# Two attentions of a decoder: masks added on TensorE, maxima taken from PSUM, tick tables moved up by one

## The chip, the cores and the metric

One Trainium2 chip; the same program runs on 8 cores, each on 16 of the 128 sequences, and no core waits for another. The metric is device microseconds of the slowest core.

## What is computed

A decoder of two layers on x of shape (128, 64, 128): 64 tokens of width 128 in each sequence. Cut to what matters here:

```python
# layer 0
x = x + attn0(ln(x))      # 16 heads of 8: softmax(q k^T / sqrt(8) + 0.3 * log(sigmoid_mask + 1e-6)) v, then Wo
x = x + scan(ln(x), ctx)  # q * running sum of ctx * ctx with a decay of 0.9
x = x + experts0(ln(x))   # 8 experts and a shared one
# layer 1
x = x + attn1(ln(x))      # latent: lat = h @ basis.T (64 wide), lt_h = lat @ M_h for 16 heads
                          # softmax(where(causal, lt_h lat^T / 8, -inf)) v, then o_w
x = x + attn_ctx(ln(x))   # 16 heads of 64 over the context, plus a gated feed-forward
x = x + experts1(ln(x))   # 8 experts
```

The first attention adds one mask for all sequences, made of sines of the two positions. The latent attention adds the causal one.

## The kernel before

A core holds its 1024 tokens as NT = 8 tiles of 128, two sequences in each. In both attentions the scores of a tile are 128 rows (the tokens) by 1024 columns (16 heads by 64 keys) and fill two PSUM banks; there is one such pair for the scores (`s_ps`) and one for turned weights (`pt_ps`).

The order is written out by hand. Each engine has a table of its own, `at_ticks(engine, (start, count, function), ...)`: in tick t it calls, in the order of the list, every function with start <= t < start + count, for the tile t - start. Engines meet through semaphores alone, so a tick is no barrier: an engine runs ahead until a wait stops it, and what stands behind the wait in its own list stops too.

The steps of a tile i in the first attention, with the lines of the second layer's latent attention behind the slash:

1. TensorE `scores` (L512 / `quarters` L1245), tick i, when the score banks are free (`added_bias`).
2. VectorE `add_bias`, tick i: scores from PSUM plus the mask into SBUF (L752 / L1671), which frees the banks, then the maximum of each head and row (L754 / L1673).
3. GpSimd `shift`, tick i: subtracts the maximum in SBUF (L400 / L1306).
4. ScalarE `exponentials` (L960 / L1877), tick i + 1.
5. TensorE `turn_weights` (L536 / L1434) and ScalarE's copy `evacuate_weights` (L965 / L1882), tick i + 2.
6. TensorE `weigh_values` (L547 / L1445), tick i + 3.
7. VectorE `normalise`, TensorE `turn_outputs` (L568 / L1462), ScalarE `evacuate_outputs` (L978 / L1886), TensorE `project_outputs` (L574 / L1467), VectorE `residual`, tick i + 4.
8. The next norms, GpSimd and ScalarE (L184), and in the first layer VectorE's scan (`cross`), ticks i + 4 to i + 6.
9. TensorE `turn_front` (L583, tick i + 7) / `turn_again` (L1502, tick i + 6), ScalarE `front` (L983, L984 / L1909, L1910) and GpSimd's split of it into two parts.

In ScalarE's lists of before, `evacuate_outputs` and `evacuate_weights` stand ahead of `front`; in the first layer `exponentials` stand ahead of both, and in the second one directly behind them. `turn_front` and `turn_again` stand near the end of TensorE's lists.

Three kinds of fill-in products (`stay_busy`, L519 / L1352) multiply a constant into a bank that is free: `busy_before_turn` in both layers, `busy_after_scores` in the first.

The experts of the first layer start at tick BODY = 11 with `hidden_products` (L43 to L45, three products for one in two parts). In the second layer the attention over the context starts at tick WIDE = 11 with `scores_wide` (again L1245), and its experts at tick 22. Between the latent tiles stand the questions of the latent heads (`ask_latent`, L1392, ticks 2 to 5), copied out by ScalarE and VectorE (`queries`, L1872 / L1664), the context (L1476 to L1491), and the questions of the wide heads (`ask`, L43 to L45 on kept_w, ticks 8 to 10). VectorE prepares the first mask with one multiplication by 0.3 (`scale_mask`, L735).

Of the kernel before, what the change touches and what calls it, by code (L numbers as in the profile page):

```python
# [16 lines left out]
P = 128  # L17
TILE = 2 * S
NT = TOK // TILE
ST = 512  # L20
# [169 lines left out]
def first_layer(nc, io, kept, early):  # L190
# [4 lines left out]
    with phase(nc, "one") as (sb, ps, sem, sems, open_block):  # L195
# [46 lines left out]

        up = sb("up", [P, UP_RING, 4, P])
# [32 lines left out]
        warm_set, warmed, bound_ready, factors_ready, mask_done, bias_ready, xn_dve = sems(  # L276
            "warm_set", "warmed", "bound_ready", "factors_ready", "mask_done", "bias_ready", "xn_dve")
# [4 lines left out]
        s_done, added_bias, topped, shifted_ready, e_ready, pt_done, pt_ready, o_done, inverted, out_ready = sems(  # L282
            "s_done", "added_bias", "topped", "shifted_ready", "e_ready", "pt_done", "pt_ready", "o_done", "inverted", "out_ready")
# [14 lines left out]
        apart_pool, apart_dve, idle_set = sems("apart_pool", "apart_dve", "idle_set")  # L298
# [7 lines left out]
        BODY, LATER, ADD_LATER = 11, 3, 4  # L306
# [39 lines left out]
        def _(sp):  # L346
# [5 lines left out]
            sp.dma_start(kept.latent_w[:, :], io["latent_w"][:, :]).then_inc(latent_in, 16)  # L352
            for dst, src in ((r_memory[:, :], io["ctxT"][:, :]), (decay[:, :], io["decay"][:, :])):
                sp.dma_start(dst, src).then_inc(ctx_in, 16)
# [19 lines left out]
        def _(pool):  # L374
# [4 lines left out]
            pool.memset(kept.idle[:, :].bitcast(F32), 1.0).then_inc(idle_set, 1)  # L379
# [7 lines left out]
            norm_invert_first(pool)  # L387
            norm_invert(pool, 1)
# [7 lines left out]

            def shift(i):
                pool.wait_ge(topped, i + 1)
                apart(pool, apart_pool)
                pool.tensor_tensor(by_head(scored[:, i % 2, :]), by_head(scored[:, i % 2, :]),  # L400
                                   top[:, i % 2, :, None].broadcast_to([P, H, S]), ALU.subtract).then_inc(shifted_ready, 1)
# [44 lines left out]
            def combine(k):  # L446
                at = sum(len(steps) for steps in COMBINED[:k])
                if k == 0:
                    pool.wait_ge(latent_in, 16)
                for n, step_of in enumerate(COMBINED[k]):  # L450
                    if at + n:
# [4 lines left out]
            at_ticks(pool, (7 + JT - 1, 1, lambda _: part_rows(JT - 1)), (6, NT, lambda i: expert_invert(pool, i)),  # L456
                     (2, 1, lambda _: spread_keys(1)), (0, NT, shift),
# [6 lines left out]
        def _(pe):  # L464
# [51 lines left out]
            def stay_busy(into, count):  # L516

                for _ in range(count):
                    pe.matmul(bank[:, into, :], kept.idle[:, :], kept.idle[:, None, :].broadcast_to([P, 4, P]), start=True, stop=True)  # L519
# [1615 lines left out]
```

## Time and profile before

| | us |
|---|---|
| median of 3 runs | 389.9 (388.98 to 390.89) |
| the profiled execution | 392.02 |
| its span, slowest core (core 0) | 390.2 |
| spans of cores 0 to 3 | 390.2, 389.5, 386.1, 383.5 |
| spans of cores 4 to 7 | 387.9, 383.3, 388.0, 384.4 |

| engine, core 0 | busy us | share | instructions |
|---|---|---|---|
| PE (TensorE products) | 344.2 | 88% | 3627 |
| PEld (its weight loads) | 270.2 | 69% | 3627 |
| DVE (VectorE) | 273.0 | 70% | 598 |
| ACT (ScalarE) | 219.5 | 56% | 415 |
| POOL (GpSimd) | 166.6 | 43% | 236 |

In the rows below, times are microseconds unless a column says ns; a row of the trace names line, engine, operation, what it writes `<-` what it reads, and in brackets how long the engine had been idle before it and what ended that. PEclk is the granted TensorE clock as a share of 2.4 GHz.

### The profile page before, as it was taken

What the parts mean: (1) busy time and instruction counts of PE and PEld (TensorE: products, weight loads), DVE (VectorE), ACT (ScalarE), POOL (GpSimd) and SP (SyncE); (2) the same over time, 40 slices, a digit from 0 to 9 for tenths busy, and PEclk for the clock granted to TensorE, in tenths of its full rate; (3) what the DMA queues carried; (4) which work ended last, traced back from release to release, by engine and by line L of the source; (5) the groups of instructions that cost most, each with busy time, mean ns of one, the idle gap of its engine ahead of it and who ended that gap; (6) DMA issues with size and microseconds to landing.
All of it is one profiled execution on the core that took longest, in us unless ns stands there. A gap on an engine that the chain in (4) does not pass through costs nothing. (4 is left out here: it accounts for less than half of the span.)

```text
span 390.2 us, 9426 instructions; the slowest of 8 cores (383.3 to 390.2 us)
## 1 busy us (share of the span) xinstructions
PE 344.2 (88%) x3627; PEld 270.2 (69%) x3627; DVE 273.0 (70%) x598; ACT 219.5 (56%) x415; POOL 166.6 (43%) x236
## 2 busy tenths in 40 slices
PE   2787979987998999958889988799999999999994
PEld 0344657775886788635677876776777788988884
DVE  4687895659979987548998348959853368565554
ACT  3967655347887679744566854426666454222220
POOL 4439798332633445427955434728932220000000
PEclk9996995899999999998999999899999999999999
DMA  7600000410000000039000003000302010000000
GB/s 183 227 2 1 3 2 2 141 37 3 0 3 0 1 2 1 3 100 279 7 2 3 2 2 111 3 0 4 109 2 55 0 55 1 3 0 29 0 2 28
DMA packets 4670, 13.70 MB, mean 35 GB/s; under 512 B 1289, under 2 KB 1426, under 8 KB 4370
## 3 DMA queue, kind: packets, MB, share of 16 engines
q1 hardware_dynamic: 4626, 13.10, 11.0%
q8 instruction: 29, 0.48, 0.5%
q14 instruction: 15, 0.12, 0.1%
HBM read 12.57 MB, written 0.52 MB: 34 GB/s over the span
## 5 line engine op out<-in xcount | busy, mean ns | idle before, releaser
L1970 ACT ACTIVATE kept_qT<-two_bank 128x512 f32<-128x512 f32 x32 | 19.0, 597 | 45.5 <-PE two_bank L45 45.4
L1803 DVE TENSOR_TENSOR kept_qT<-two_bank,kept_qT 128x512 f32<-128x512 f32 x32 | 21.8, 690 | 21.9 <-PE two_bank L45 19.8
L429 POOL TENSOR_TENSOR kept_x<-one_key_memory,kept_x 128x512 f32<-128x512 f32 x18 | 25.3, 1406 | 26.6 <-ACT one_key_memory L1029 24.5
L43 PE MATMUL one_bank<-kept_xnT_high,one_up_high 128*128 128x512 f32 x72 | 29.7, 412 | 5.5 <-DVE one_key_memory L841 5.3
L841 DVE SCALAR_TENSOR_TENSOR one_key_memory<-one_bank,one_up_b,one_key_memory 128x512 f32<-128x512 f32 x36 | 26.0, 746 | 8.8 <-ACT one_key_memory L1007 8.4
L1628 PEld LDWEIGHTS two_bank<-two_key_memory,kept_qT 128*128 128x128 f32 x256 | 30.6, 192 | 1.4 <-issue 0.3
L1628 PE MATMUL two_bank<-two_key_memory,kept_qT 128*128 128x128 f32 x256 | 31.2, 275 | 0.2 <-DVE kept_x L1816 0.2
L1007 ACT ACTIVATE one_key_memory<-one_bank,one_up_b 128x512 f32<-128x512 f32 x36 | 24.4, 693 | 12.0 <-PE one_bank L45 9.1
L45 PE MATMUL one_bank<-kept_xnT_high,one_up_low 128*128 128x512 f32 x72 | 28.2, 392 | 0.0
L44 PE MATMUL one_bank<-kept_xnT_low,one_up_high 128*128 128x512 f32 x72 | 28.1, 391 | 0.0
L43 PE MATMUL two_bank<-kept_xnT_high,two_up_high 128*128 128x512 f32 x64 | 26.6, 415 | 0.0
L45 PE MATMUL two_bank<-kept_xnT_high,two_up_low 128*128 128x512 f32 x64 | 25.2, 393 | 0.0
L44 PE MATMUL two_bank<-kept_xnT_low,two_up_high 128*128 128x512 f32 x64 | 25.0, 391 | 0.0
L1029 ACT ACTIVATE one_key_memory<-one_bank,one_cw 128x128 f32<-128x128 f32 x64 | 18.2, 375 | 5.8 <-PE one_bank L639 5.6
L1306 POOL TENSOR_TENSOR two_scored<-two_scored,two_top 128x1024 f32<-128x1024 f32 x8 | 15.2, 1903 | 11.8 <-DVE two_top L1673 11.6
L43 PEld LDWEIGHTS one_bank<-kept_xnT_high,one_up_high 128*128 128x128 f32 x72 | 13.5, 188 | 9.2 <-issue 6.8
L639 PEld LDWEIGHTS one_bank<-one_down_memory,one_key_memory 128*128 128x128 f32 x144 | 18.0, 191 | 2.5 <-issue 0.8
L400 POOL TENSOR_TENSOR early_scored<-early_scored,one_top 128x1024 f32<-128x1024 f32 x8 | 15.3, 1916 | 10.2 <-DVE one_top L754 10.0
L1338 POOL TENSOR_TENSOR two_e<-two_e,two_inv 128x1024 f32<-128x1024 f32 x8 | 15.2, 1905 | 10.3 <-DVE two_inv L1743 10.3
L519 PE MATMUL one_bank<-kept_idle 128*128 128x512 f32 x56 | 19.4, 477 | 0.0
L1331 POOL TENSOR_TENSOR two_scored<-two_scored,two_top 128x1024 f32<-128x1024 f32 x8 | 15.2, 1905 | 9.4 <-DVE two_top L1736 9.2
L1816 DVE SCALAR_TENSOR_TENSOR kept_x<-two_bank,two_cw,kept_x 128x128 f32<-128x128 f32 x64 | 17.9, 342 | 1.9 <-PE two_bank L1628 1.6
(327 smaller groups left out, 939.8 us busy)
## 6 DMA issues: line engine op xcount, KB each, us to landing
one_up<-in_up SPq DMA_DIRECT2D x3, 768.0 KB, 8.7
two_ao_memory<-in_up SPq DMA_DIRECT2D x4, 512.0 KB, 4.8
two_wout<-in_xout SPq DMA_DIRECT2D x1, 1024.0 KB, 12.5
two_key_memory<-in_down SPq DMA_DIRECT2D x1, 1024.0 KB, 5.9
kept_latent_w<-in_latent_w SPq DMA_DIRECT2D x1, 576.0 KB, 8.3
one_down_memory<-in_down SPq DMA_DIRECT2D x1, 576.0 KB, 5.2
kept_x<-in_x SPq DMA_DIRECT2D x2, 256.0 KB, 5.8
one_r_memory<-in_ctxT SPq DMA_DIRECT2D x1, 512.0 KB, 8.5
```

The costliest lines, as they stand in the source:

```text
L43: pe.matmul(out, w_high, m_high, start=True, stop=False)
L44: pe.matmul(out, w_high, m_low, start=False, stop=False)
L45: return pe.matmul(out, w_low, m_high, start=False, stop=True)
L429: pool.tensor_tensor(rows, weighed[:, n % RING], rows, ALU.add).then_inc(added, 1)
L519: pe.matmul(bank[:, into, :], kept.idle[:, :], kept.idle[:, None, :].broadcast_to([P, 4, P]), start=True, stop=True)
L639: last = pe.matmul(bank[:, EXPERT_BANK + n % 2, at], hidden[:, m % R, at], down[:, y, :], start=True, stop=True)
L841: dve.scalar_tensor_tensor(out=prod[:, m % R, hf, :], in0=bank[:, H_BANK + 2 * hf + 1, :], scalar=up_b[:, ei, 2 * hf + 1:2 * hf + 2], in1= ...
L1007: act.activation(first[:, m % R, hf, :], bank[:, H_BANK + 2 * hf, :], ACT.Identity, bias=up_b[:, ei, 2 * hf:2 * hf + 1]).then_inc(first_re ...
L1029: last = act.activation(weighed[:, n % RING, j, :], product[:, j, :], ACT.Copy, scale=cw[:, s * JT + j, y:y + 1])
L1628: last = pe.matmul(bank[:, EXPERT_BANK + m % 2, at], hidden[:, m % RING, c, at], down[:, m % E, c, :], start=(c == 0), stop=(c == 1))
L1803: dve.tensor_tensor(hidden[:, m % RING, hf, :], bank[:, H_BANK + 2 * hf + 1, :], first[:, m % RING, hf, :], ALU.mult)\
L1970: act.activation(first[:, m % RING, hf, :], bank[:, H_BANK + 2 * hf, :], ACT.Silu).then_inc(first_ready, 1)
```

## The change

- The masks come onto the scores by TensorE. In the first layer `scores` adds two F32R parts of the mask through an identity (`kept.same`), two products of 512 columns for each half, four a tile. In the second one a causal table (0 or -2^100, 64 columns, broadcast over the heads) goes into the banks first, two products a tile, and the quarters accumulate on it.
- VectorE's `shift` takes the maximum from PSUM and subtracts from PSUM into SBUF; the score banks are free when that ends (`shifted_ready`). GpSimd's `shift` and VectorE's addition are gone.
- The first mask is parted once: ScalarE writes the high part (times 0.3, rounded to F32R), VectorE the rest; `scale_mask` is gone.
- All tables of both attentions start one tick earlier from the turning of the weights on, and so do BODY, WIDE, the questions, the context and the feed-forward.
- In ScalarE's lists `evacuate_weights` stands behind `front` and the norms, last in the tick; in the second layer `exponentials` stand first.
- The fill-in products before the turn are gone in the first layer, and two instead of three in five ticks of the second; those after the scores stand in two ticks instead of three.
- The causal table comes by a small load behind `latent_w`, and GpSimd copies the identity and the table once each. In the second layer the values and the bias row use other banks, and the four questions at ticks 8, 9 and 10 (2, 2 and 4) are now four at each of ticks 8 and 9.

The diff, cut to its core (first layer, then second):

```diff
-        BODY, LATER, ADD_LATER = 11, 3, 4
+        BODY, LATER, ADD_LATER = 10, 3, 4
...
+            sp.dma_start(kept.seen[:, :], io["causal"][:, :]).then_inc(latent_in, 16)
...
+            pool.wait_ge(project_in, 16)
+            pool.tensor_copy(kept.same[:, :], ident).then_inc(same_set, 1)
...
-            def shift(i):
-                pool.wait_ge(topped, i + 1)
-                apart(pool, apart_pool)
-                pool.tensor_tensor(by_head(scored[:, i % 2, :]), by_head(scored[:, i % 2, :]),
-                                   top[:, i % 2, :, None].broadcast_to([P, H, S]), ALU.subtract).then_inc(shifted_ready, 1)
...
+                wait(pe, shifted_ready, i)
...
+                if i == 0:
+                    pe.wait_ge(mask_parted_low, 1)
+                for hf in range(2):
+                    columns = slice(hf * ST, (hf + 1) * ST)
+                    pe.matmul(s_ps[:, columns], kept.same[:, :], mask_high[:, columns], start=False, stop=False)
+                    last = pe.matmul(s_ps[:, columns], kept.same[:, :], mask_low[:, columns], start=False, stop=True)
...
-                     (3, NT - 1, lambda k: busy_before_turn(k + 1)),
-                     (4, JT, turn_outputs), (2, NT, turn_weights), (4 + JT, JT, lambda k: turn_outputs(JT + k)),
-                     (4, NT, project_outputs), (3, NT, weigh_values), *late(7, turn_front), (2, 2, turn_context),
+                     (BODY, 2 * EX, hidden_products), (NT, BODY - NT, busy_after_scores),
+                     (3, JT, turn_outputs), (1, NT, turn_weights), (3 + JT, JT, lambda k: turn_outputs(JT + k)),
+                     (3, NT, project_outputs), (2, NT, weigh_values), *late(6, turn_front), (2, 2, turn_context),
...
+            def part_mask():
+                dve.wait_ge(mask_parted_high, 1)
+                dve.scalar_tensor_tensor(out=mask_low[:, :], in0=bias[:, :], scalar=0.3, in1=mask_high[:, :].bitcast(F32),
+                                         op0=ALU.mult, op1=ALU.subtract).then_inc(mask_parted_low, 1)
...
-            def add_bias(i):
+            def shift(i):
                 dve.wait_ge(s_done, i + 1)
-                if i == 0:
-                    dve.wait_ge(bias_ready, 1)
+                dve.tensor_reduce(top[:, i % 2, :], by_head(s_ps), axis=AX.X, op=ALU.max).then_inc(topped, 1)
+                dve.wait_ge(topped, i + 1)
                 wait(dve, e_ready, i - 1)
-                dve.tensor_tensor(scored[:, i % 2, :], s_ps, bias[:, :], ALU.add).then_inc(added_bias, 1)
-                dve.wait_ge(added_bias, i + 1)
-                dve.tensor_reduce(top[:, i % 2, :], by_head(scored[:, i % 2, :]), axis=AX.X, op=ALU.max).then_inc(topped, 1)
+                dve.tensor_tensor(by_head(scored[:, i % 2, :]), by_head(s_ps), top[:, i % 2, :, None].broadcast_to([P, H, S]), ALU.subtract)\
+                    .then_inc(shifted_ready, 1)
...
-                     (4, NT, evacuate_outputs), (2, NT, evacuate_weights), (NT, 1, lambda _: exponentials(NT - 1)),
-                     (2, 1, lambda _: spread_keys(1)), (0, 2, square_context), (2, 2, evacuate_context), *late(7, front),
-                     (3, UP_RING, part_up), (BODY + 1, EX - UP_RING, lambda k: part_up(UP_RING + k)), (5, NT, normalise_cross),
-                     *late(6, normalise_front), *each(LOGITS[1:], lambda _: route_exponentials(1), 1), *each(MIX, evacuate_mix),
+                     (0, 1, lambda _: keys(1)), (0, 2, values), (1, NT, exponentials), (1, 1, lambda _: queries(1)),
+                     (3, NT, evacuate_outputs),
+                     (2, 1, lambda _: spread_keys(1)), (0, 2, square_context), (2, 2, evacuate_context), *late(6, front),
+                     (3, UP_RING, part_up), (BODY + 1, EX - UP_RING, lambda k: part_up(UP_RING + k)), (4, NT, normalise_cross),
+                     *late(5, normalise_front), (1, NT, evacuate_weights), *each(LOGITS[1:], lambda _: route_exponentials(1), 1), *each(MIX, evacuate_mix),
...
-        WIDE, BODY, LATER = 11, 22, 2
+        WIDE, BODY, LATER = 10, 21, 2
...
+                wait(pe, shifted_ready, i)
+                for hf in range(2):
+                    pe.matmul(s_ps[:, hf * ST:(hf + 1) * ST], kept.same[:, :], kept.causal[:, None, :].broadcast_to([P, HP, S]), start=True, stop=False)
+                quarters(pe, i, keys_all, start=False).then_inc(s_done, 1)
...
-                     (WIDE + 7, NT, turn_last), (3, 5, lambda k: busy_before_turn(k + 1)),
-                     (4, JT, turn_outputs), (2, NT, turn_weights),
-                     (4 + JT, JT, lambda k: turn_outputs(JT + k)), (4, NT, project_outputs), (3, NT, weigh_values),
-                     (6, NT, turn_again), *each(CONTEXT, turn_context), *each(CONTEXT, context_keys, 1),
+                     (WIDE + 7, NT, turn_last), (2, 5, lambda k: busy_before_turn(k + 1)),
+                     (3, JT, turn_outputs), (1, NT, turn_weights),
+                     (3 + JT, JT, lambda k: turn_outputs(JT + k)), (3, NT, project_outputs), (2, NT, weigh_values),
+                     (5, NT, turn_again), *each(CONTEXT, turn_context), *each(CONTEXT, context_keys, 1),
...
-            at_ticks(dve, (4, NT - 1, normalise), *asks(queries, BY_DVE, 1)[1][:2], (WIDE + 6, NT, residual_wide), (WIDE + 2, NT, sums),
-                     (0, NT, add_bias), (WIDE, NT, mask_scores), (4, NT, residual),
+            at_ticks(dve, (3, NT - 1, normalise), *asks(queries, BY_DVE, 1)[1][:1], (WIDE + 6, NT, residual_wide), (WIDE + 2, NT, sums),
+                     (0, NT, shift), (WIDE, NT, mask_scores), (3, NT, residual),
                      (0, 2, values), *asks(queries, BY_DVE)[0], (1, 2, measure_context), (2, 2, normalise_context),
...
-                     (4, NT, evacuate_outputs), (2, NT, evacuate_weights), (1, NT, exponentials), (WIDE + 3, NT, evacuate_wide),
-                     (6, NT, front), (WIDE + 7, NT, last_front), *asks(queries, BY_ACT)[2], *feeds(tangents),
-                     (4, 1, part_weights), (6, 1, part_w1), (WIDE + 4, NT, outputs_wide), (5, NT, normalise_again),
+                     (1, NT, exponentials), (3, NT, evacuate_outputs), (WIDE + 3, NT, evacuate_wide),
+                     (5, NT, front), (WIDE + 7, NT, last_front), *asks(queries, BY_ACT)[2], *feeds(tangents),
+                     (4, 1, part_weights), (6, 1, part_w1), (WIDE + 4, NT, outputs_wide), (4, NT, normalise_again), (1, NT, evacuate_weights),
```

## Rows read from the trace of the kernel before

**Rows 1.** Head line of the page: the span.
```profile
span 390.2 us, 9426 instructions; the slowest of 8 cores (383.3 to 390.2 us)
```
**Rows 2.** Groups of lines, core 0, then core 5 (two): ns min/median/max, first, last start.
```profile
L512 PE MATMUL one_bank<-one_key_memory,early_q_all x64: 589/640/1111, 18.2 to 52.4; 64*64 64x512 f32 x64
...
L43 PE MATMUL one_bank<-kept_xnT_high,one_up_high x72: 387/389/500, 79.9 to 156.0; 128*128 128x512 f32 x72
...
L1245 PE MATMUL two_bank<-kept_keys,kept_qT x512: 218/218/313, 170.8 to 211.3; 64*64 64x64 f32 x171
...
L1245 PE MATMUL two_bank<-two_key_memory,kept_qT x512: 218/218/267, 234.3 to 276.0; 64*64 64x64 f32 x171
...
L512 PE MATMUL one_bank<-one_key_memory,early_q_all x64: 589/640/1057, 18.0 to 51.9; 64*64 64x512 f32 x64
...
L43 PE MATMUL one_bank<-kept_xnT_high,one_up_high x72: 387/389/500, 73.6 to 149.6; 128*128 128x512 f32 x72
```
**Rows 3.** Windows, cores 0 and 5: us, PE PEld DVE ACT POOL, PEclk, DMA, GB/s.
```profile
60.00:70.00 10.00, 9.63 (x57) 7.69 (x56) 5.92 (x19) 5.33 (x13) 6.95 (x13) 0.50 0.01 2
...
60.00:70.00 10.00, 8.29 (x98) 6.52 (x96) 8.56 (x27) 6.85 (x16) 8.66 (x18) 1.00 0.25 78
```
**Rows 4.** Timeline of core 0 at a stall: start, duration, engine, line [idle before].
```profile
55.96 1.06 ACT L960 ACTIVATE early_e<-early_scored 128x1024 f32<-128x1024 f32 x1 [1.40 <-POOL early_scored L400]
...
57.23 0.30 PEld L574 LDWEIGHTS one_bank<-one_project_w,early_angle_memory 128*128 128x128 f32 x2 [2.24 <-ACT early_angle_memory L978]
```
**Rows 5.** Groups of four lines, core 0, VectorE and GpSimd around the scores (ns).
```profile
L752 DVE TENSOR_TENSOR early_scored<-one_bank,early_bias x8: 1192/1225/1227, 19.3 to 56.6; 128x1024 f32<-128x1024 f32 x8
...
L754 DVE TENSOR_REDUCE one_top<-early_scored x8: 1220/1220/1220, 20.6 to 57.9; 128x16 f32<-128x1024 f32 x8
...
L400 POOL TENSOR_TENSOR early_scored<-early_scored,one_top x8: 1902/1904/1969, 22.0 to 59.7; 128x1024 f32<-128x1024 f32 x8
...
L735 DVE TENSOR_SCALAR early_bias<-early_bias x1: 673/673/673, 18.0 to 18.0; 128x1024 f32<-128x1024 f32 x1
```
**Rows 6.** Timeline: three fill-in products (core 5), an addition out of SBUF (core 0).
```profile
47.78 0.96 PE L519 MATMUL one_bank<-kept_idle 128*128 128x512 f32 x3
...
223.86 1.19 DVE L1702 TENSOR_TENSOR two_w_low<-two_oT_memory,two_w_high 128x1024 fp32r<-128x1024 f32 x1
```
**Rows 7.** Timeline of core 5 in the first attention, one turn_front to the next.
```profile
58.18 0.33 PE L583 MATMUL one_bank<-one_project_w,one_r_memory 128*128 128x128 f32 x1
...
58.55 0.28 ACT L983 ACTIVATE kept_xnT_high<-one_bank 128x128 fp32r<-128x128 f32 x1 [0.96 <-PE one_bank L583]
...
59.28 1.03 PE L536 MATMUL one_bank<-one_project_w,early_e 128*128 128x128 f32 x8
...
59.79 0.48 ACT L184 ACTIVATE one_r_memory<-kept_x,one_eln_shift,one_eln_rstd 128x128 f32<-128x128 f32 x1
...
62.25 0.33 PE L583 MATMUL one_bank<-one_project_w,one_r_memory 128*128 128x128 f32 x1
```
**Rows 8.** Timeline of core 0 in the latent attention, one turn_again to the next.
```profile
210.44 1.06 ACT L1924 ACTIVATE two_w_high<-two_oT_memory 128x1024 fp32r<-128x1024 f32 x1
...
218.92 0.33 PE L1502 MATMUL two_bank<-kept_weights,kept_xn 128*128 128x128 f32 x1
...
219.29 0.46 ACT L1909 ACTIVATE kept_xnT_high<-two_bank,kept_weights 128x128 fp32r<-128x128 f32 x1
...
219.99 0.49 ACT L184 ACTIVATE kept_xn<-kept_x,two_xln_shift,two_xln_rstd 128x128 f32<-128x128 f32 x1
...
220.96 1.04 PE L1434 MATMUL two_bank<-kept_weights,two_e 128*128 128x128 f32 x8
...
222.31 1.02 ACT L1882 ACTIVATE two_pt<-two_bank 128x1024 f32<-128x1024 f32 x1
...
223.93 0.33 PE L1502 MATMUL two_bank<-kept_weights,kept_xn 128*128 128x128 f32 x1
```
**Rows 9.** Timeline of core 0: one question of the latent heads.
```profile
189.12 1.09 PE L1392 MATMUL two_bank<-kept_keys,kept_latent_w 64*64 64x512 f32 x8 [0.81 <-ACT kept_qT L1872]
```

## What the change was predicted to do

> **What bounds the kernel now.** I read the span first: 390.2 us on the slowest core, 383.3 on the fastest [rows 1]. The profiled execution took 392.0 us, 1.8 more than its span and 2.1 more than the median of the runs, 389.9. Then the starts of the stages [rows 2]: on core 0 the first attention runs from its first scores (18.2, line 512) to the first expert product (79.9, line 43), the latent attention from 170.8 (line 1245) to the first scores of the wide attention (234.3). That is 61.7 us for the eleven ticks before the experts and 63.5 us for the eleven ticks before the wide attention, 5.6 and 5.8 us a tick. Core 5 reaches its experts at 73.6, 6.3 us earlier, with the same program. The table by stretches tells why [rows 3]: from 60 to 70 us core 0 was granted 0.50 of the clock, 1.2 GHz, and core 5 all of it, 2.4 GHz. Nothing outside the two attentions changes, so the question is what ten ticks cost in each.
>
> In these ticks no engine is simply full. They are chains through five queues, each served in the order of its own table. One row shows how a queue passes a delay on [rows 4]: TensorE stood 2.24 us at line 574, for ScalarE's copy of line 978. That copy was not late by itself; it was queued on ScalarE behind the exponential of line 960, which waited for GpSimd's subtraction. In the ticks that follow, the granted clock is the low one [rows 3].
>
> **What leaves.** Sixteen GpSimd subtractions of 1.9 us leave (eight at line 400 [rows 5], eight at line 1306), and VectorE's 16 additions with them. VectorE now takes the maximum (1.22) and subtracts (taken at the 1.23 of the addition from PSUM that it replaces) [rows 5]: its work per tile stays 2.45 us, and the way from scores to exponential gets shorter by 1.9. One tick less in each table, if ticks kept their length, would give 5.6 + 5.8 = 11.4 us. That is the bound on the side of gain.
>
> **What comes, with one answer each.** Masks on TensorE: in the first attention four 512-column products per tile for three or four fillers of the same size; three of these took 0.96 us to the end of the last [rows 6], so four are about 1.2, and I count 0.95 for their issue. In the latent attention it is two for the one filler dropped in each of five ticks: at most 16 x 0.25 - 5 x 0.25 = 2.8 us in all. Masks and scores are one chain now: the two banks of scores are held until the subtraction ends, so a tile can't follow faster than 1.0 + 0.95 (scores and masks) + 2.45 + gaps = 4.6 us in the first attention, 4.1 in the latent one. Splitting the first mask adds a ScalarE pass of 1.06 and makes a VectorE pass of 0.67 one of 1.2, so the first tile's masks start near 19.7 and its exponential ends near where it did; cost 0 to 1.5 us, since the second keys and the values are queued behind the masks on TensorE; I take that inside the first tick below. The small load behind latent_w on SyncE's queue and the copy of the identity on GpSimd end before 18 us: 0, and about 0.5 if they did not. The wait for the causal table at the start of the latent stage goes, but the second scores still wait for the normalised rows: 0.
>
> Reading the maximum from PSUM: the addition from PSUM took 1.225 us, one of the same size out of SBUF alone 1.19 [rows 5, 6], so 0.03 us each. The Trainium skill ("VectorE: DVE Perf Modes", the section on the TRN2 errata) speaks against the change here: a fixed 120 cycles for PSUM against 58 for SBUF at 0.96 GHz, an estimate of 65 ns for each maximum, 1.0 us for the sixteen against my 0.5. It hangs on no other number here.
>
> **What is moved: the copy of the turned weights.** In ScalarE's tables evacuate_weights goes from a place ahead of front to the last place of the tick, and from the tile of two ticks ago to that of the last one. In the old order front waits at the end of a tick for TensorE, and the copy that TensorE needs next is already behind it. In the new one this chain closes on itself, once fronts run (tick 6 of the first attention, tick 5 of the latent): TensorE's turn_front (turn_again) is the last of its tick; ScalarE's front waits for it; behind front stand the normalisations, evacuate_weights(t-1) and, first thing in the next tick, the exponential of tile t; TensorE's turn_weights(t) waits for that, and behind it stand its outputs and the next turn_front.
>
> First attention, a round at the full clock [rows 7]: turn_front to front 0.37 (58.18 to 58.55); front, one part of the expert weights and two normalisations 1.72 (58.55 to 60.27); the copy of the weights 1.02 [rows 8]; the exponential 1.06 [rows 4]; a gap of 0.05; turn_weights to turn_front 2.97 (59.28 to 62.25): 7.2 us. The old round was 4.07 (58.18 to 62.25). Ticks 7 and 8 have the whole round, tick 9 (no exponential) about 4.9.
>
> Latent attention [rows 8]: 0.37 + 1.19 (219.29 to 220.48) + 1.02 + 1.06 + 0.05 + 2.97 (220.96 to 223.93) = 6.7, against 5.0 from one turn_again to the next (218.92 to 223.93). ScalarE's copies for the context and the split of w1 (1.06, line 1924) stand in the same rounds: 6.7, 8.3 and 7.5.
>
> **The ticks, one after the other.** I set each engine's list against the others with these durations, at 2.4 GHz. First attention, ticks 0 to 5: 5.9 (scores, wait for the split mask, keys, values), 4.9, 4.8, 5.8 and 5.7 (exponentials behind ScalarE's copies of the context), 4.7. Tick 6 starts at 18.2 + 31.8 = 50.0, its turn_front at 54.5. Core 5 had that at 58.2 [rows 7] from a start at 18.0 [rows 2], so this is a gain of about 3.8. Then 7.2 + 7.2 + 4.9 and 1.9 to the experts make 75.7, where core 5 took 15.4 for 21.2: 5.8 given back. Net +2.0 against the undisturbed core.
>
> Latent attention from 170.8: 5.8, 6.2, 8.0 (TensorE's first questions wait for ScalarE's and VectorE's copies, the exponential behind them; one question of 1.09 waited 0.81 [rows 9]), 9.6 (the same; then the scores of tile 4 wait for two more copies on VectorE, which are now queued behind residual(0), and that needs the outputs of the same tick), 5.4. The first turn_again is at 205.8 + 4.6 = 210.4, the next at 217.1, 225.4 and 232.9, where the last two were at 218.9 and 223.9 [rows 8]. From 223.9 the old kernel took 10.4 to the wide scores [rows 2, 8]; two questions more now stand behind the last turn, which I take at 0.9 each, near the 1.09 of a latent one [rows 9]: 12.2 us, to 245.1 instead of 234.3, +10.8.
>
> Sum: 390.2 + 2.0 + 10.8 = 403.0 of span, if the slowest core loses to the low clock what core 0 lost (6.3); plus 1.8, less the 2.1 by which the profiled execution lies above the median: **402.5 us**. Bounds: if no core falls to the low clock in the new kernel, 396; if the gaps of 2.5 to 3.5 us that I get on TensorE in ticks 7 and 8 of the latent attention bring the low clock there too, 5 to 7 us more, 408 to 410; if my ticks 2 to 4 of the latent stage are each a microsecond too long and both rounds too, 8 less, 394.
>
> **Rivals.** *The tick is saved.* The round is cheap or ScalarE catches up, and only the held score banks lengthen short ticks. Of core 0's ticks few are shorter than 4.6; about 2.5 us in the first attention and 0 in the latent are lost of the 11.4: 381. For it: GpSimd's stalls go [rows 4], and VectorE no longer collides with that pass. Against it: the order of ScalarE's list, which is in the code. It decides from the mean tick: ten ticks beat eleven below 6.2 and 6.35 us. *The round binds, the clock pays for it.* Denser products in ticks 0 to 7 keep the high clock on the slowest core (-6.3), and the latent stage loses half of what I count: 389 to 393. *Low clock in both attentions*: at half clock the 2.97 of TensorE's share in a round becomes 5.9; two rounds more than I count, 408. *It doesn't do what it says*: the new waits give back exactly one tick per layer, 390.
>
> **Chances.** Forecast, 395 to 406: 0.52. Low clock in both, above 406: 0.15. Half the loss, 391.9 to 395: 0.13. Within 0.5%, about what a measurement can tell from no change here: 0.06. Tick saved, around 381: 0.14. So slower 0.80, same 0.06, faster 0.14. The range leaves out the saved tick and a part of the low-clock case: 391 to 410.
>
> **What would show it.** Right: in the chain of waits ScalarE's front lines wait for TensorE, TensorE waits for the exponential at the turning of the weights, and from one turn_again to the next it takes 6.7 us or more; the wide scores start 74 us after the first latent scores instead of 63.5; the experts start near 76 at full clock. Wrong: turning of the weights that starts right behind the scores from tick 6 on, rounds under 5.5 us, or VectorE's two passes as the longest wait of TensorE. If the maximum from PSUM took 2 us instead of 1.22, the held banks would be the bound, and the loss would lie in all ticks evenly.

## Result: 414.3 us, slower by 5.9%, twice the loss that was forecast

The changed kernel takes 414.3 us (median of 4 runs, 413.6 to 414.7) against 390.4 for the kernel before in the same runs: a ratio of 1.0587, with an interval of 1.055 to 1.0625. The sign was forecast; the time lies above the range of 391 to 410. The profiled execution spans 412.8 us on core 1, the slowest. In some runs of this program the cores of one or more pairs show a lower granted clock than the others and the time is some per cent longer; all numbers here and below are from runs and cores without that.

From the page of the changed kernel: the head line, the busy times, and the granted clock in 40 slices of 10.3 us.

```profile
span 412.8 us, 9444 instructions; the slowest of 8 cores (405.6 to 412.8 us)
...
PE 359.6 (87%) x3650; PEld 280.5 (68%) x3650; DVE 266.0 (64%) x598; ACT 219.9 (53%) x416; POOL 136.1 (33%) x221
...
PEclk9999995569999999989989759999999999999998
```

GpSimd lost the 30 us that the change took from it, and VectorE 7. TensorE is busy for 15 us more, with 23 products more and many of them longer at the lower clock (line 43: 774 ns at most, 389 in the median). The clock row has two dips, one in each attention. The groups of core 1 give the stages (as [rows 2]):

```profile
L512 PE MATMUL one_bank<-one_key_memory,early_q_all x64: 589/600/641, 19.7 to 55.7; 64*64 64x512 f32 x64
...
L43 PE MATMUL one_bank<-kept_xnT_high,one_up_high x72: 387/389/774, 83.7 to 162.2; 128*128 128x512 f32 x72
...
L1250 PE MATMUL two_bank<-kept_keys,kept_qT x512: 218/218/363, 177.9 to 228.4; 64*64 64x64 f32 x171
L1250 PE MATMUL two_bank<-two_key_memory,kept_qT x512: 218/218/268, 258.0 to 298.4; 64*64 64x64 f32 x171
```

The first attention takes 64.0 us for ten ticks (61.7 for eleven on core 0 before, 55.6 on core 5), the latent one 80.1 (63.5). The largest wait of ScalarE and of TensorE in each attention, from the waits of core 1 (first the first attention, then the latent one; total, times, longest):

```profile
ACT kept_xnT_high L987 <- PE one_bank L585: 11.3, 4, 3.1
PEld one_bank L538 <- ACT early_e L964: 7.9, 5, 3.0
...
ACT kept_xnT_high L1914 <- PE two_bank L1508: 12.3, 5, 3.1
PEld two_bank L1439 <- ACT two_e L1882: 9.4, 6, 3.3
```

ScalarE's front (L987, L1914) waits for TensorE's last turn of the tick (L585, L1508), and TensorE's turning of the weights (L538, L1439) waits for ScalarE's exponential. These are the two sides of the round that the prediction described. One turn of it, from the timeline of core 5:

```profile
61.90 0.48 PE L585 MATMUL one_bank<-one_project_w,one_r_memory 128*128 128x128 f32 x1
...
62.41 0.28 ACT L987 ACTIVATE kept_xnT_high<-one_bank 128x128 fp32r<-128x128 f32 x1 [2.92 <-PE one_bank L585]
...
64.03 1.02 ACT L969 ACTIVATE early_pt_memory<-one_bank 128x1024 f32<-128x1024 f32 x1
...
64.94 1.06 ACT L964 ACTIVATE early_e<-early_scored 128x1024 f32<-128x1024 f32 x1
...
66.05 1.97 PE L538 MATMUL one_bank<-one_project_w,early_e 128*128 128x128 f32 x8 [1.96 <-ACT early_e L964]
...
71.16 0.48 PE L585 MATMUL one_bank<-one_project_w,one_r_memory 128*128 128x128 f32 x1
```

turn_front, front, two norms, the copy of the weights, the exponential, the turning, the next turn_front: 9.26 us. ScalarE's share is as forecast (4.2 from 61.9 to 66.05); TensorE's share, forecast at 2.97, is 5.11. The table by stretches from one turn to the next says why (core 1; after the stretch and its length: busy PE, PEld, DVE, ACT, POOL, then the granted clock; four in the first attention, one into its experts, then the latent one from its first turn_again to the wide scores):

```profile
54.75:63.90 9.15, 6.09 (x60) 4.07 (x56) 6.88 (x17) 3.96 (x8) 6.32 (x13) 0.89 0.00 0
63.90:73.16 9.26, 6.93 (x51) 5.35 (x50) 3.55 (x11) 3.86 (x8) 3.05 (x8) 0.50 0.43 148
73.16:80.18 7.02, 6.65 (x46) 5.10 (x44) 3.56 (x11) 2.91 (x7) 0.95 (x3) 0.50 0.01 3
80.18:83.70 3.52, 3.52 (x15) 3.13 (x14) 0.55 (x2) 1.32 (x4) 1.95 (x6) 0.50 0.00 0
83.70:90.00 6.30, 6.30 (x17) 4.72 (x17) 1.13 (x3) 1.60 (x3) 0.52 (x2) 0.57 0.01 3
...
219.18:225.42 6.24, 6.15 (x120) 4.24 (x116) 4.93 (x9) 3.81 (x7) 2.20 (x4) 1.00 0.01 3
225.42:234.02 8.60, 6.50 (x146) 5.41 (x142) 3.83 (x8) 4.75 (x8) 1.81 (x6) 0.91 0.01 2
234.02:243.40 9.38, 6.07 (x50) 5.00 (x48) 2.09 (x6) 3.99 (x7) 1.66 (x4) 0.50 0.00 0
243.40:252.62 9.22, 8.70 (x67) 6.48 (x65) 2.94 (x8) 3.95 (x8) 1.65 (x4) 0.67 0.01 2
252.62:258.00 5.38, 4.50 (x65) 4.14 (x62) 1.95 (x5) 2.87 (x6) 1.42 (x4) 1.00 0.00 0
```

On core 1 the clock falls to its lower level, 1.2 GHz, near the end of the first round, stays there until well into the experts, and is there again for most of two rounds of the latent stage. All eight cores show both: 0.50 to 0.66 granted from 60 to 80 us, 0.50 to 0.69 from 230 to 240. On cores 1, 2 and 5 the first stretch reached into the experts; on the other five it ended before them.

The first round has something that is not of the round. ScalarE's second norm in it waited for GpSimd, which was in a pass of 2.36 us over `latent_w` (core 5):

```profile
51.77 2.36 POOL L441 TENSOR_TENSOR kept_latent_w<-kept_latent_w 128x1024 f32<-128x1024 f32 x1
...
55.58 0.49 ACT L184 ACTIVATE one_r_memory<-kept_x,one_eln_shift,one_eln_rstd 128x128 f32<-128x128 f32 x1 [1.13 <-POOL one_eln_shift L155]
```

These 1.13 us are part of the 2.54 for which TensorE then stood, shortly before the clock fell.

One thing in the part on the change was incomplete: the fill-ins after the scores stand in two ticks, but twice in each, so there are 16 products in place of 12.

### The profile page after: what moved, and what is told of

Its sections match the earlier page's. It is cut to its first block and busy times, and to the rows that moved or that the text cites. A ratio compares the mean times of both kernels' runs of the same rounds, so it can differ in the third digit from the quotient of the medians.

```text
span 412.8 us, 9444 instructions; the slowest of 8 cores (405.6 to 412.8 us)
## 1 busy us (share of the span) xinstructions
PE 359.6 (87%) x3650; PEld 280.5 (68%) x3650; DVE 266.0 (64%) x598; ACT 219.9 (53%) x416; POOL 136.1 (33%) x221
## 5 line engine op out<-in xcount | busy, mean ns | idle before, releaser
L45 PE MATMUL one_bank<-kept_xnT_high,one_up_low 128*128 128x512 f32 x72 | 28.9, 402 | 0.0
L1033 ACT ACTIVATE one_key_memory<-one_bank,one_cw 128x128 f32<-128x128 f32 x64 | 18.2, 374 | 5.8 <-PE one_bank L641 5.6
L641 PE MATMUL one_bank<-one_down_memory,one_key_memory 128*128 128x128 f32 x144 | 19.0, 277 | 0.0
L1330 POOL TENSOR_TENSOR two_scored<-two_scored,two_top 128x1024 f32<-128x1024 f32 x8 | 15.2, 1904 | 9.7 <-DVE two_top L1741 9.6
L1337 POOL TENSOR_TENSOR two_e<-two_e,two_inv 128x1024 f32<-128x1024 f32 x8 | 15.2, 1903 | 8.8 <-DVE two_inv L1748 8.8
L1674 DVE TENSOR_REDUCE two_top<-two_bank 128x16 f32<-128x1024 f32 x8 | 9.8, 1225 | 12.9 <-PE two_bank L1250 12.9
L1439 PE MATMUL two_bank<-kept_weights,two_e 128*128 128x128 f32 x64 | 9.6, 298 | 7.7 <-ACT two_e L1882 7.6
```

Of the source, the lines that this page charges most:

```text
L45: return pe.matmul(out, w_low, m_high, start=False, stop=True)
L641: last = pe.matmul(bank[:, EXPERT_BANK + n % 2, at], hidden[:, m % R, at], down[:, y, :], start=True, stop=True)
L1033: last = act.activation(weighed[:, n % RING, j, :], product[:, j, :], ACT.Copy, scale=cw[:, s * JT + j, y:y + 1])
```

## Experiments

All are cut from the changed kernel. Rounds are from one turn_front, or turn_again, to the next. In the four kernels with the old ticks (e3, e7, e9, e10) the fill-ins after the scores stand twice in three ticks, 24 products for the 12 of the kernel before.

**Masks without the tables** (e3_masks_alone). All starting ticks, ScalarE's order and the fill-ins before the turn in the first layer are as before; those of the second layer stay two instead of three. For example:

```diff
-                     (3, NT, project_outputs), (2, NT, weigh_values), *late(6, turn_front), (2, 2, turn_context),
+                     (4, NT, project_outputs), (3, NT, weigh_values), *late(7, turn_front), (2, 2, turn_context),
```

> Masks on TensorE and maximum and subtraction from PSUM on VectorE as in the changed kernel, but all tick tables, ScalarE's order, the grouping of the questions and the fill-ins before the turn in the first layer (3 or 4) as in the kernel before: eleven ticks in each attention. Theory (the moved tables and the order cost all of the loss): as fast as before or a little faster, 385 to 391, since GpSimd's sixteen passes of 1.9 us leave the way to the exponential. Rival (the masks and the held banks cost it): 400 or more, ticks longer than 5.8 us from the first tile on.

Cores 0 to 5 spanned 387.7 to 392.7, first attention 59.6 to 60.7, latent 63.8 to 67.2, rounds of 5.0 and 5.9 in the first attention. Most of the loss is gone, so the masks and the held banks do not cause it; a small gain did not show, which the next run explains.

**The same without the first layer's fill-ins before the turn** (e7_masks_no_fill).

```diff
-                     (3, NT - 1, lambda k: busy_before_turn(k + 1)),
```

> As e3_masks_alone (masks on TensorE, maximum and subtraction from PSUM, eleven ticks and the old order), but without the fill-ins before the turn in the first attention. In e3_masks_alone TensorE was busy for all of 50 to 60 us, with three or four fill-ins and four mask products a tile; its first attention took 60 us where undisturbed cores of before took 55.4 to 56.7. Theory (the masks take the place of the fill-ins, so both together are too much for TensorE): 56 to 57.5 us for the first attention, the latent one as there (64), spans of 385 to 387 on undisturbed cores. Rival (masks and held banks cost those 4 us by themselves): 60 us again.

388.9 us, ratio 0.9935 (0.9914 to 0.9957): first attention 56.4 to 57.8, latent 63.3 to 64.4. Masks on TensorE with the two passes from PSUM are a small gain once the fill-in products make room for them; what the fill-ins alone cost the kernel before was not tried.

**No fill-ins before the turn at all** (e10_no_fill_at_all, e10_again).

```diff
-                     (WIDE + 7, NT, turn_last), (3, 5, lambda k: busy_before_turn(k + 1)),
+                     (WIDE + 7, NT, turn_last),
```

> e7_masks_no_fill without the fill-ins before the turn in the latent attention too (ten products of 512 columns in five ticks). Theory (TensorE was busy for all of 190 to 210 us there, so each one lies on the way): 1 to 2 us less in the latent attention, 387 to 388 against 388.9. Rival (they hold the clock): a granted clock under 1.00 in 185 to 230 us and 389 to 393.

387.1 us, but from one run alone, so it was timed again:

> The same kernel as e10_no_fill_at_all (masks on TensorE, eleven ticks, the old order, no fill-ins before the turn in either attention), timed again, since the other cores' disturbance left only one clean run of it. Theory: 386 to 388 us, a ratio of 0.986 to 0.992 to the kernel before. Rival (the fill-ins of the latent attention were hidden): 388.9 as e7_masks_no_fill.

386.6 us, ratio 0.9883 (0.9849 to 0.9916), the fastest version here; the latent attention 61.0 to 63.8. The clock stayed at 1.00 from 190 to 230 us without the fill-ins. Head line of its page:

```profile
span 385.6 us, 9440 instructions; the slowest of 8 cores (382.2 to 385.6 us)
```

**The copy last, with the old ticks** (e9_copy_last_old_ticks). On e7_masks_no_fill, evacuate_weights is moved in both layers:

```diff
-                     (4, NT, evacuate_outputs), (2, NT, evacuate_weights),
+                     (4, NT, evacuate_outputs),
...
-                     *late(6, normalise_front), *each(
+                     *late(6, normalise_front), (2, NT, evacuate_weights), *each(
```

> e7_masks_no_fill (masks on TensorE, eleven ticks) with ScalarE's order of the changed kernel: the copy of the turned weights last in its tick, behind front and the norms, the exponential first. The weights are still turned one tick after their exponential, as in the kernel before. Theory (the round closes only where the turning stands in the same tick as the exponential; the copy's place alone adds at most a wait of the next turning for its bank): 0 to 5 us over e7_masks_no_fill, 389 to 394, rounds near 5 us at the high clock. Rival (the copy behind front closes a round by itself): rounds of 6 us or more in both attentions, 400 or more.

398.5 and 398.7 in two runs: the theory's bound of 394 was missed, and the rival's 400 just so. The rival's rounds of 6 us or more came in the first attention (6.15 to 8.2), in the latent one only the first was as long (6.53, 5.62, 5.62). The copy behind front closes a round by itself, not through the exponential but because the next turning waits for its banks to be copied. A wait of its core 3, in the timeline:

```profile
61.91 1.06 PE L538 MATMUL one_bank<-one_project_w,early_e 128*128 128x128 f32 x8 [1.89 <-ACT early_pt_memory L969]
```

It is the forecast round less the exponential: 7.2 - 1.06 = 6.14 in the first attention, 6.7 - 1.06 = 5.64 in the latent one; 6.15 and 5.62 were measured at the full clock (the first latent round, 6.53, had TensorE busy for 6.16).

**The copy ahead of front, with the new ticks** (e1_copy_ahead).

```diff
-                     (3, NT, evacuate_outputs),
+                     (3, NT, evacuate_outputs), (1, NT, evacuate_weights),
...
-                     *late(5, normalise_front), (1, NT, evacuate_weights), *each(
+                     *late(5, normalise_front), *each(
```

> The changed kernel with one thing undone in ScalarE's two lists: the copy of the turned weights stands ahead of front again (behind evacuate_outputs), for the same tile and in the same tick as in the changed kernel. The exponential stays where it is. Theory (a round closed by the copy behind front): each round of the first attention (9.2 us from one turn_front to the next in the changed kernel) and of the latent one (6.2 to 9.4) loses the 1.02 of the copy and little else, since the exponential still stands behind front: 5 to 7 us in all, 407 to 410. Rival (the copy's place is harmless, and the low clock or the held score banks are the cost): 413 to 415. A third: the copy alone closes the round; then the loss goes, 390 to 395.

409.4 us, ratio 1.0471 (1.0359 to 1.0584). The second round is 6.11 where the clock held (7.2 - 1.02 = 6.18). The first is 7.37 at the full clock, with the same wait of 1.14 us for GpSimd in it. So each of the two moves closes a round, and with both in it the round is about 1 us longer still (7.04 in the next run). One first-attention round at the full clock each, from the tables by stretches of e7_masks_no_fill (neither), e1_copy_ahead (the exponential in the round) and e9_copy_last_old_ticks (the copy in it):

```profile
64.50:69.48 4.98, 4.61 (x55) 3.84 (x53) 3.67 (x12) 2.92 (x7) 3.23 (x9) 1.00 0.00 0
```

```profile
62.03:68.14 6.11, 3.91 (x52) 3.01 (x48) 3.61 (x12) 3.86 (x8) 2.99 (x7) 1.00 0.07 10
```

```profile
64.92:71.07 6.15, 4.82 (x57) 3.76 (x53) 3.55 (x12) 2.92 (x7) 2.99 (x7) 1.00 0.24 63
```

**Gaps filled, the order kept** (e5_fill_gap). Here the whole round of the changed kernel is seen at the full clock.

```diff
+            def fill_gap(k):
+                pe.wait_ge(out_ready, k + 4)
+                for _ in range(12):
+                    pe.matmul(bank[:, O_BANK, 256:512], kept.same[:, :], kept.same[:, None, :].broadcast_to([P, 2, P]), start=True, stop=True)
...
-                     (3, JT, turn_outputs), (1, NT, turn_weights),
+                     (3, JT, turn_outputs), (6, 3, fill_gap), (1, NT, turn_weights),
```

> The changed kernel with twelve more fill-in products of 256 columns on TensorE ahead of the turning of the weights, in three ticks of the first attention (6 to 8) and four of the latent one (6 to 9): they lie in the 2.5 us in which TensorE waits for the exponential. The order of ScalarE's list stays. Theory (the round is closed by the order; the gaps in it bring the low clock, which makes it longer): the clock stays at 2.4 GHz longer, rounds of 7 to 7.5 us instead of 9.2 in the first attention, 403 to 409 in all. Rival (the clock does not follow the gaps): the same clock, 414 to 417, since the products add to the way.

404.5 to 409.5 us, ratio 1.0470 (1.0278 to 1.0661), although it does 84 products more. The interval is wide and overlaps that of the changed kernel, so the rounds decide and not the whole time. Its core 5, with a clock of 0.995 overall, by stretches (first attention from its first turn_front, then the latent one):

```profile
54.13:61.16 7.03, 6.57 (x72) 4.86 (x68) 5.57 (x13) 3.86 (x8) 3.42 (x10) 1.00 0.01 2
61.16:68.20 7.04, 5.36 (x65) 4.58 (x62) 3.85 (x13) 3.86 (x8) 3.14 (x7) 1.00 0.32 93
68.20:72.89 4.69, 3.75 (x48) 2.94 (x46) 3.26 (x11) 2.81 (x7) 1.42 (x4) 1.00 0.39 157
...
207.30:214.67 7.37, 7.37 (x132) 5.72 (x128) 5.19 (x10) 3.81 (x7) 2.20 (x4) 1.00 0.01 2
214.67:222.61 7.94, 7.46 (x159) 6.25 (x155) 3.77 (x8) 4.76 (x8) 1.42 (x4) 1.00 0.01 2
222.61:229.77 7.16, 5.11 (x64) 4.29 (x60) 1.31 (x7) 3.99 (x7) 1.42 (x4) 1.00 0.01 2
229.77:237.92 8.15, 7.63 (x81) 6.14 (x77) 3.73 (x9) 3.95 (x8) 2.19 (x4) 1.00 0.00 0
```

7.03, 7.04 and 4.69 where 7.2, 7.2 and 4.9 were forecast. From 54 to 75 us six of the eight cores were granted 1.00, the other two 0.84. Filling the gaps alone brings the first attention to between 57.1 and 59.5 on the eight cores, from between 60.5 and 64.2, so the low clock follows from the gaps. In the latent stage the fill-ins cost time of their own: the first round is 7.37 with TensorE busy throughout, 6.24 in the changed kernel, and the last one, 8.15, holds 1.60 us of them. The first of the three groups also moves turn_front, by 1.4 us on core 5, and GpSimd's pass is then out of the way.

**The round opened, ten ticks kept** (e2_exp_own_tick).

```diff
-                     (0, 1, lambda _: keys(1)), (0, 2, values), (1, NT, exponentials), (1, 1, lambda _: queries(1)),
-                     (3, NT, evacuate_outputs),
+                     (0, 1, lambda _: keys(1)), (0, 2, values), (1, 1, lambda _: queries(1)),
+                     (3, NT, evacuate_outputs), (1, NT, evacuate_weights), (0, NT, exponentials),
...
-                     (1, NT, exponentials), (3, NT, evacuate_outputs), (WIDE + 3, NT, evacuate_wide),
+                     (3, NT, evacuate_outputs), (1, NT, evacuate_weights), (0, NT, exponentials), (WIDE + 3, NT, evacuate_wide),
```

> The changed kernel with ScalarE's list turned so that no round closes: copy of the turned weights of the last tile, then the exponential of the tile of this tick, both ahead of front; all ticks, masks, fill-ins as in the changed kernel. TensorE then turns weights whose exponential ended in the tick before. Theory (closed round): from one turn_front to the next about 5 us at the high clock, the first attention 52 to 56 us instead of 60 to 64, the latent one 62 to 67 instead of 77 to 80, in all 384 to 394. Rival (masks on TensorE and held score banks cost it): 405 to 415. Rival (the clock falls for another reason): rounds near 5 us in the first tiles but the granted clock still at 0.5 in 60 to 75 us, 398 to 405.

393.9 us in one run, spans of 387.2 to 391.7 on cores 0 to 5; latent 65.5 to 67.4, first attention 57.5 to 59.6, which misses the 52 to 56 of the theory. Turning ScalarE's two lists gives back some 20 of the 24 us.

**And VectorE's order turned too** (e6_open_order).

```diff
-            at_ticks(dve, (3, NT, normalise), *each(LOGITS[:1], route_scores), (BODY, 2 * EX, products), (5, NT, cross), (0, NT, shift),
+            at_ticks(dve, (3, NT, normalise), *each(LOGITS[:1], route_scores), (BODY, 2 * EX, products), (0, NT, shift), (5, NT, cross),
...
-                     (0, NT, shift), (WIDE, NT, mask_scores), (3, NT, residual),
-                     (0, 2, values), *asks(queries, BY_DVE)[0], (1, 2, measure_context), (2, 2, normalise_context),
+                     (0, NT, shift), (WIDE, NT, mask_scores), *asks(queries, BY_DVE)[0], (3, NT, residual),
+                     (0, 2, values), (1, 2, measure_context), (2, 2, normalise_context),
```

> The kernel with the exponential in its own tick and the copy of the weights ahead of it, both ahead of front (as in e2_exp_own_tick), with two more exchanges on VectorE: in the first attention shift stands ahead of cross, in the latent one the copies of the questions ahead of the residual. In e2_exp_own_tick TensorE still stood 1.36 and 2.06 us for the score banks, as the maximum waited behind cross, and then fell to half the clock. Theory (with the round open, the held score banks are the next limit, and they cost only where the maximum stands behind other work): the first attention 52 to 55 us at the high clock, the latent one 64 to 65, cores without a disturbance at 382 to 386 of span against 390.5 in e2_exp_own_tick; the clock no longer at half in 55 to 70 us. Rival (the order within VectorE doesn't matter): 389 to 392.

394.2 us, ratio 1.0061 (1.0031 to 1.009): no gain over e2_exp_own_tick in the first attention (57.8 to 61.9), 1 to 2 us in the latent one (63.3 to 65.0). The spans were 386.4 to 391.7, so the expectation of 382 to 386 was wrong. Two stretches between turn_fronts on its core 1, a wait from its list there, and, in the second fence, two rows of its timeline:

```profile
54.92:61.82 6.90, 5.14 (x60) 3.40 (x56) 6.44 (x11) 3.83 (x8) 4.92 (x9) 1.00 0.00 0
61.82:68.95 7.13, 5.26 (x53) 4.11 (x50) 6.31 (x21) 3.97 (x8) 4.70 (x10) 0.82 0.08 12
...
PE one_bank L570 <- DVE early_angle_memory L760: 2.8, 2, 1.5
```

```profile
54.99 2.43 POOL L441 TENSOR_TENSOR kept_latent_w<-kept_latent_w 128x1024 f32<-128x1024 f32 x1
55.21 2.37 DVE L789 TENSOR_TENSOR kept_x<-kept_x,one_r_memory 128x128 f32<-128x128 f32 x1
```

VectorE is busy for 6.44 of 6.90 us and 6.31 of 7.13, and TensorE waits for its normalised outputs (L760). In the first stretch 2.37 of the 6.44 are one addition that takes 0.29 elsewhere and stood beside GpSimd's pass over `latent_w`; the second has no such row. With the round open, VectorE, partly held up by GpSimd, fills these ticks of the first attention; in the latent one TensorE is busy for all of 200 to 210 us on core 0. So the tick that is saved comes back in longer ticks, and eleven with the old order are no slower (56.4 to 57.8, and 63.3 to 64.4). That VectorE is the bound is read from these rows; no run took work from it or moved GpSimd's pass.

**VectorE's copies ahead of the residual** (e4_copies_first): the second exchange above, alone.

> The changed kernel with VectorE's list of the latent attention turned in one place: its copies of the latent questions stand ahead of the residual of the same tick instead of behind it. In the changed kernel the scores of tile 4 waited 1.22 us for these copies, which stood behind residual(0). Theory (this queue is a small part of the loss): the first turn_again 1 to 2 us earlier, the rest as in the changed kernel, 411 to 413.5. Rival (it is the main cost in the first half of the latent stage): 5 us or more.

412.5 us, ratio 1.0531 (1.0494 to 1.0568), whose interval overlaps that of the changed kernel. From the first latent scores to the first turn_again it took 38.0 to 41.4 us on the eight cores (median 39.3), against 39.3 to 41.3 (median 40.5): about 1 us. A small part, as the theory had it.

**Fewer fill-ins after the scores** (e8_fewer_fill_ins).

```diff
-                     (BODY, 2 * EX, hidden_products), (NT, BODY - NT, busy_after_scores),
+                     (BODY, 2 * EX, hidden_products),
```

> The changed kernel without one of the two groups of fill-ins after the scores: the changed table has busy_after_scores twice in each of ticks 8 and 9 of the first attention, 16 products in place of 12; here the group at the head of the tick is left out, 8 products. In the changed kernel they ran at half the clock, 0.5 us each, the last ones with turn_outputs and the gate's products ready behind them. Theory: 1 to 2 us less in the first attention, 412 to 413. Rival (they fill gaps and hold the clock): the same or slower, 414 to 416.

414.7 us, ratio 1.0588 (1.0554 to 1.0622): nothing gained, as the rival had it. On core 1 the first round is 10.35 us and the third 5.93, for 9.15 and 7.02 in the changed kernel; but there three other cores have 10.2 to 10.3 and 5.4 to 5.5 as well. That these products hold the clock is not shown.

## Right and wrong, step by step

The steps of the sum for the slowest core, beside core 1 of the changed kernel and core 5 of e5_fill_gap (the same order at the full clock, with the fill-ins), in us:

| stretch | forecast | changed, core 1 | gaps filled, core 5 |
|---|---|---|---|
| to the first scores | 18.2 | 19.7 | 17.7 |
| to the first turn_front | 36.3 | 35.1 | 36.4 |
| from there to the experts | 21.2 + 6.3 for the clock | 28.9 | 20.7 |
| experts, to the latent scores | 90.9 | 94.2 | 91.7 |
| to the first turn_again | 39.6 | 41.3 | 40.8 |
| the next three turns | 22.5 | 24.2 | 22.5 |
| to the wide scores | 12.2 | 14.6 | 13.5 |
| the rest | 155.9 | 154.8 | 154.7 |
| span | 403.1 | 412.8 | 398.0 |

- *The closed round* was right in place and members, and in the first attention in length: 7.03, 7.04 and 4.69 at the full clock for 7.2, 7.2 and 4.9. Without the 6.3 for the clock the forecast is 396.8, and the same order with the gaps filled takes 398.0. That these two agree so well is partly luck. The way to the first turn_again was forecast 1.2 us too short, the latent rounds each 0.3 to 0.5 too long (6.24, 7.94 and 7.16 at the full clock for 6.7, 8.3 and 7.5), and 398.0 holds the fill-ins. The first latent round is hardly a wait at all: TensorE is busy for 6.15 of its 6.24 us, and the sign of 6.7 us or more from one turn_again to the next fails there. Two things were left out: GpSimd's pass in the first round (1.13 us), and that the copy behind front closes a round even where the exponential is out of it (e9_copy_last_old_ticks).
- *The clock* is the step that failed: the mechanism was in the sum, its size and reach were not. The sum took 6.3 us on one core in the first attention, as before, none in the experts and none in the latent stage; the low clock in both attentions was a rival, at 0.15 and 408, and in kind it came true, though its 408 left out the experts. Measured, every core falls in both. On core 1 the first attention took 64.0 us, 57.1 with the gaps filled: 6.9 (there the fill-ins cost 1.4 us ahead of the first turn_front and put GpSimd's 1.13 out of the way, which nearly cancel). The experts took 94.2 for 91.7, as the low clock reached into them: 2.5 (on cores 1, 2 and 5; 0 to 0.5 on the others). For the latent stage I add up its parts at the full clock: 40.8 to the first turn, then 6.24 (changed kernel), 7.94 and 7.16 (e5_fill_gap), 6.77 (e6_open_order) and 5.38 (changed kernel), 74.3 by this estimate, which is also the forecast; it took 80.1: 5.8. Together that is 15.2 us where the sum had 6.3, and 8.9 of the 9.7 by which the span missed.
- *The last term of the latent stage*, 12.2 us from the fourth turn to the wide scores, came to 14.6 in the changed kernel. It leaves 6.8 from the fourth turn to the fifth, and that is what e6_open_order takes there, with the same questions in the same tick (core 1):

```profile
219.64:226.41 6.77, 6.28 (x68) 4.75 (x65) 3.72 (x9) 3.04 (x7) 2.20 (x4) 1.00 0.01 2
```

  The changed kernel's 9.22 at a granted clock of 0.67, with TensorE busy for 8.70 of them, are the same work at the low clock; the 8.15 of e5_fill_gap hold twelve fill-ins.
- *The sum* itself has a slip: 403.0 + 1.8 - 2.1 is 402.7, not 402.5.
- *The tick that is saved*: the rival at 381 needed the round to be cheap. Even with it opened ten ticks were no faster than eleven (394.2 us for 388.9), so the 11.4 us were not there to be had in these orders.
- *Masks on TensorE and two passes from PSUM* were rightly taken as harmless; together with the fill-ins taken out they are worth 1.2%, which I had not looked for. The kernel before without its fill-ins was not tried, so the parts of the two are open.
- *Reading from PSUM.* The groups of the maximum on core 1, first and second layer:

```profile
L750 DVE TENSOR_REDUCE one_top<-one_bank x8: 1192/1224/1226, 22.4 to 57.7; 128x16 f32<-128x1024 f32 x8
...
L1674 DVE TENSOR_REDUCE two_top<-two_bank x8: 1224/1225/1226, 180.0 to 228.7; 128x16 f32<-128x1024 f32 x8
```

1.224 us against 1.220 out of SBUF [rows 5]. The Trainium skill ("VectorE: DVE Perf Modes", the section on the TRN2 errata) led to an estimate of 65 ns more for each; the trace shows 4 to 5 ns, and the measurement decides.

## What to carry to other kernels

When a step moves to another place in an engine's list, follow the waits once around from the last step of one tick to the last of the next: if two engines wait for each other within it, the sum of that way is the tick, whatever the engines' shares. Price the gaps in that round at TensorE's lower clock too, on every core and past the end of the stage: here it came to 15 us on the slowest core by the estimate above, where the sum had 6. And a saved tick is only worth its length if no engine's work fills the ticks that remain.

## What was not expected of the hardware

On core 5 of the changed kernel a gap of 2.5 us was followed by 27 us at the lower clock (14 to 17 us on five other cores). Windows of 1 us:

```profile
55.00:56.00 1.00, 0.43 (x2) 0.00 (x0) 0.82 (x4) 0.42 (x2) 0.73 (x4) 1.00 0.00 0
56.00:57.00 1.00, 0.00 (x0) 0.00 (x0) 0.97 (x2) 1.00 (x3) 0.90 (x3) 1.00 0.00 0
57.00:58.00 1.00, 0.03 (x1) 0.03 (x1) 1.00 (x1) 0.92 (x1) 0.83 (x3) 1.00 0.00 0
58.00:59.00 1.00, 1.00 (x9) 0.94 (x9) 1.00 (x3) 0.00 (x0) 0.90 (x2) 1.00 0.00 0
59.00:60.00 1.00, 0.63 (x4) 0.30 (x2) 0.31 (x1) 0.28 (x1) 0.36 (x1) 0.90 0.00 0
60.00:61.00 1.00, 1.00 (x19) 0.93 (x20) 0.65 (x3) 0.00 (x0) 0.00 (x0) 0.50 0.00 0
```

TensorE stood from 55.4 to 58.0, worked again at 2.4 GHz until 59.8, and then went at 1.2 GHz, through two more rounds and into the experts. On core 5 of e5_fill_gap, with that stretch filled, the granted clock was 1.00 in all rounds.

In e6_open_order an addition of VectorE that takes 0.29 us took 2.37 beside a GpSimd pass of 2.43 (the two rows above). The Trainium skill ("SBUF — State Buffer", section "Who interferes with whom") states that a VectorE instruction with two SBUF inputs contends with a GpSimd instruction that reads SBUF, because its second input comes through a read interface that they share. The trace agrees: this addition reads two SBUF tiles, and it took 2.37 against 0.29.
